# Causal mask of a self-attention: a GpSimd select on the exponentials in place of a mask matmul, and the mask of the maximum pass written first

## The chip, the core and the metric

The kernel runs on one NeuronCore of a Trainium2 chip. Five engines work side by side, each through its own list of instructions in order: TensorE (PE, with its weight load shown as PEld), VectorE (DVE), ScalarE (ACT), GpSimd (POOL) and SyncE (SP), which issues the DMAs. They meet through semaphores: an instruction waits until a counter has reached a value, and raises one when it is done. The metric is the device time of one execution in microseconds. Three runs of the kernel before took 1915.0, 1915.32 and 1919.28 us; the median is 1915.32 us.

## What is computed

Four sequences of 1024 rows of 256 values pass through a decoder layer (self-attention, cross-attention, feed-forward) and then a second cross-attention with a layer norm. The change touches the self-attention only. Cut to that:

```
qkv = x @ qkv_w.T                      # 16 heads of 16
scores = einsum('bhqd,bhkd->bhqk', q, kh) / sqrt(D)
scores = where(allowed_pos, scores, NEG)     # blocks of 64 kept or not
causal = triu(ones((S, S), bool), k=1)
scores = where(causal, -inf, scores)         # no future keys
p = softmax(scores, axis=-1)
out = einsum('bhqk,bhkd->bhqd', p, vh)
```

The softmax of a query needs its largest score over the keys that are not in its future, the exponentials of the scores less that, and their sum.

## The kernel before

After a prologue (operands of the context, the choice of kept blocks, the queries and keys of the first sequence) the program goes through four like stretches, one for each sequence; three are turns of a loop and the fourth is written out. A stretch starts behind a barrier of all engines and has two parts: an attention part, and then the rest of the layers for that sequence, into which the queries, keys and maxima of the next one are woven by a planner. The planner's order holds in the second part alone. The attention part is written out by hand, and all that follows here is in it, but for the maxima of the first four heads, which are made with the same helper in the second part.

The attention part has four groups (g = 0 to 3) of four heads, and each group has 12 steps (s = 0 to 11; `STEPS`, line 84). A step takes one half of the queries (512) and one tile of 128 keys, for four heads. In 8 of the 12 steps, the diagonal ones, the key tile lies inside the half: only the queries from the tile on are computed (512, 384, 256 or 128 of them), and in the first 128 of those the upper triangle is masked. Per step:

- PE, `scores` (lines 990 to 1004): for each head a matmul (L1000) puts keys by queries into one of three banks. In a diagonal step a second matmul (L1003) adds minus 1e30 above the diagonal, by multiplying a mask tile by the identity.
- ACT (L1170): one exponential for each head, from the bank to `probs`. The trace calls that tile U, since it lies in a buffer of that name. `exp_done` counts the exponentials.
- PE, `values` (L1014): for the step before, the four heads' exponentials times the values, added up in a bank of outputs. It waits until the exponentials of its step are done.

In between, PE, DVE and SP prepare the next group's maxima. `max_scores` (line 978) makes 38 tiles for a group (`MAX_TILES`): queries by keys, one bank each (L973 for the scores, L975 for the mask, one mask matmul behind each of the 32 diagonal pieces; a bank holds four pieces of 128 columns, or two of 256, or one). DVE reduces each bank to its row maxima (L1294); there are two banks, so PE waits for DVE before the third tile. `MAX_AT` spreads the tiles over the steps, 38 over the first 8 steps of group 0 and 38 over 12 steps afterwards; group 3 has none. The maxima enter the scores as two more rows of the queries, so that the exponential needs no further input; they get there by a transpose, a copy and two DMAs (L987, L1177, L876, L878).

PE's order in step k is: the scores of three heads, half of the maximum tiles, the scores of the fourth head, `values` of step k-1, the other half of the tiles. Everything on PE is strictly in that order.

POOL has two jobs at the start of a stretch, before the second part needs it. It waits for the DMA of the sequence's rows (`ld_cur`, L866) and adds a bias to them in eight instructions (L932); then it waits for the DMA of a mask of the last cross-attention (`ld_mask`, L871, the sixth that SP issues in the stretch) and turns it into numbers (L934). It then has nothing until the second part's layer norms (L942). All seven DMAs of SP (L866 to L872) are issued at the start of the stretch.

Of the kernel before, what the change touches and what calls it, by code (L numbers as in the profile page):

```python
# [27 lines left out]
ALU = mybir.AluOpType  # L28
# [3 lines left out]
P = 128  # L32
# [11 lines left out]
HALF = 512  # L44
G = 4
# [35 lines left out]
MAX_TILES = max_tiles()  # L81
# [476 lines left out]
def layers(nc, a, scr, out):  # L558
    ctx = ExitStack()
    with ctx:  # L560
# [3 lines left out]
        def sem(n):  # L564
            sems.append(ctx.enter_context(nc.semaphore(n)))
            return sems[-1]
# [18 lines left out]
        mask = sb("mask", [P, P], BF16)  # L585
# [56 lines left out]
        ln_var, ln_rstd, xn_ready = sem("ln_var"), sem("ln_rstd"), sem("xn_ready")  # L642
        xb_ready, b0_ready, b2_ready, y_ready, stored = sem("xb_ready"), sem("b0_ready"), sem("b2_ready"), sem("y_ready"), sem("stored")
        xin_ld = [sem("xin_ld0"), sem("xin_ld1")]
        zeroed = sem("zeroed")
        hi_ready, rest_ready, mid_ready, parts_ready = (sem(n) for n in ("hi_ready", "rest_ready", "mid_ready", "parts_ready"))
        spilled, stacked = [sem("spilled0"), sem("spilled1")], [sem("stacked0"), sem("stacked1")]
        vec = sem("vec")
# [130 lines left out]
        def region(b, self_phase, pre, nb):  # L779
# [71 lines left out]

            groups = range(NG if self_phase else 0)
            all_steps = [(g, s) for g in groups for s in range(NS)]

            with nc.Block(no_gpsimd_drain=True) as block:
                @block.sync
# [70 lines left out]
                def _(pool):  # L927
                    if self_phase:

                        pool.wait_ge(ld_cur, 16)  # L930
                        for t in range(TT):
                            pool.tensor_tensor(cur[:, t, :], cur[:, t, :], rows["bsa"][:], ALU.add).then_inc(xb_ready, 1)  # L932
                        pool.wait_ge(ld_mask, 16)
                        pool.tensor_scalar(mask_rows[0:M, :], mask_in, NEG, None, ALU.mult).then_inc(mask_ready, 1)  # L934
                    if not self_phase:

                        pool.memset(QS[KEEP_ROW:P, :, :].bitcast(F32), 0.0).then_inc(zeroed, 1)
# [24 lines left out]
                def _(pe):  # L962
# [5 lines left out]

                    def max_tile(o, g, m):

                        for hd, i, k0, w, c, diag in MAX_TILES[m][0]:
                            h = g * G + hd
                            last = pe.matmul(o[:, c:c + w], QS[:, h, i * P:(i + 1) * P], KS[:, h, k0:k0 + w], start=True, stop=not diag)  # L973
                            if diag:
                                last = pe.matmul(o[:, c + w - P:c + w], identb[:], mask[:], start=False, stop=True)  # L975
                        return last

                    def max_scores(lo, hi):
# [10 lines left out]

                    def scores(g, s, heads):  # L990

                        hf, j, n0, diag = STEPS[s]
                        if s == 0 and g and heads[0] == 0:
                            pe.wait_ge(m_rows, 16 * g)
                        for hd in heads:
                            n, h = (g * NS + s) * G + hd, g * G + hd
                            if n >= 3:
                                pe.wait_ge(exp_done, n - 2)
                            o = sT_ps[n % 3]
                            last = pe.matmul(o[:, n0:HALF], KS[:, h, j * P:(j + 1) * P], QS[:, h, hf * HALF + n0:(hf + 1) * HALF],  # L1000
                                             start=True, stop=not diag)
                            if diag:
                                last = pe.matmul(o[:, n0:n0 + P], mask[:], identb[:], start=False, stop=True)  # L1003
                            last.then_inc(sT_ready, 1)

                    def values(g, s):

                        hf, j, n0, _ = STEPS[s]
                        k, w = g * NS + s, 2 * g + hf
                        pe.wait_ge(exp_done, G * (k + 1))  # L1010
                        if j == 0 and w >= 2:
                            pe.wait_ge(o_evac, w - 1)
                        for hd in range(G):
# [463 lines left out]
```

## Time and profile before

| | |
|---|---|
| median of three runs | 1915.32 us (1915.0 to 1919.28) |
| the profiled execution, its span | 1916.0 us |
| PE, busy | 1668.4 us (87%), 9738 matmuls |
| DVE, busy | 1034.5 us (54%) |
| ACT, busy | 957.3 us (50%) |
| POOL, busy | 253.7 us (13%) |
| mean granted clock of PE | 0.928 |
| attention parts start (first L1000) | 236.10, 664.93, 1091.86 and 1516.30 us |
| end of the last attention part | 1650.2 us |

The span of the profiled execution is its whole time: the runs' median lies 0.7 us below it. Busy time of PE counts a matmul from its start to its modelled end, and these overlap; what a matmul takes from the engine is the step from its start to the start of the next. An attention part takes about 134 us, four of them about 540 us, or 28% of the span.

### The profile page before, as it was taken

The page shows a single profiled execution, that of the slowest core. Times are in us where ns is not written, and L with a number is a line of the kernel's source. Part 1 is how long each engine was busy: PE and PEld are TensorE (multiplying, and loading weights), DVE is VectorE, ACT ScalarE, POOL GpSimd, SP SyncE. Part 2 cuts the span into 40 slices and gives each one's busy share as a digit, 9 for nine tenths or more (in the row PEclk, how much of TensorE's full clock was granted, in tenths as well). Part 3 has the DMA queues.
Part 4 walks back from the last instruction along what each step waited for, and adds up shares of the span by engine and source line. Part 5 has one row for each costly group of instructions (what it writes and reads, how often), then busy time and mean ns, then how long its engine had stood idle before and what let it go on. Part 6 is the DMA issues. An engine that isn't in the chain of part 4 may idle for free. (4 is left out here: it accounts for less than half of the span.)

```text
span 1916.0 us, 28878 instructions
## 1 busy us (share of the span) xinstructions
PE 1668.4 (87%) x9738; PEld 1118.3 (58%) x9738; DVE 1034.5 (54%) x2072; ACT 957.3 (50%) x2807; POOL 253.7 (13%) x441
## 2 busy tenths in 40 slices
PE   7766599789999799779998799789998899889986
PEld 5553144367887534358886433368886533478875
DVE  4554577175555477176555386176555575345543
ACT  3524056565543256566543256566543266555542
POOL 2011010031111110121111200131110200111111
PEclk9877599899999799899999799899999899889997
DMA  6346420040410110050400200050400300000000
GB/s 214 165 171 136 76 97 2 12 105 8 86 23 6 61 57 2 14 111 1 101 8 9 101 15 3 13 111 1 102 7 9 113 2 3 2 1 1 7 9 9
DMA packets 64439, 94.45 MB, mean 49 GB/s; under 512 B 8215, under 2 KB 58444, under 8 KB 61436
## 3 DMA queue, kind: packets, MB, share of 16 engines
q1 hardware_dynamic: 64294, 92.55, 18.1%
q8 instruction: 86, 1.41, 0.3%
q14 instruction: 59, 0.48, 0.1%
HBM read 59.64 MB, written 32.83 MB: 48 GB/s over the span
## 5 line engine op out<-in xcount | busy, mean ns | idle before, releaser
L1294 DVE TENSOR_REDUCE mxp<-bank 128x1 f32<-128x512 f32 (+3 forms) x608 | 379.1, 659 | 175.2 <-PE bank L975 136.0
L1170 ACT ACTIVATE U<-bank 128x512 f32<-128x512 f32 (+3 forms) x768 | 323.3, 495 | 203.9 <-PE bank L1003 150.7
L1238 ACT ACTIVATE prob<-bank,neg 128x77 f32<-128x77 f32 x1024 | 248.4, 342 | 132.4 <-DVE neg L1381 130.1
L973 PE MATMUL bank<-KS,QS 128*128 128x512 bf16 (+3 forms) x768 | 234.6, 350 | 64.2 <-DMA KS<-scr_parts 35.6
L1000 PE MATMUL bank<-QS,KS 128*128 128x512 bf16 (+3 forms) x768 | 211.3, 334 | 43.3 <-issue 16.9
L1247 ACT COPY probT<-bank 128x512 f32<-128x512 f32 (+1 forms) x192 | 97.9, 521 | 221.3 <-PE bank L1105 220.3
L973 PEld LDWEIGHTS bank<-KS,QS 128*128 128x128 bf16 x768 | 76.6, 102 | 223.3 <-DVE mxp L1294 130.2
L1343 DVE TENSOR_TENSOR cur<-bank,cur 128x256 f32<-128x256 f32 x128 | 54.2, 423 | 269.1 <-PE bank L1055 268.8
L942 POOL TENSOR_SCALAR norms<-norms 128x1 f32<-128x1 f32 x120 | 29.0, 242 | 1262.2 <-DVE norms L1339 1261.6
L1381 DVE TENSOR_REDUCE neg<-bank 128x4 f32<-128x308 f32 x256 | 120.9, 474 | 91.0 <-PE bank L1055 87.9
L1014 PE MATMUL bank<-U,V 128*17 128x512 f32 (+3 forms) x1536 | 160.4, 491 | 0.0
L1055 PE MATMUL bank<-A,x4T 128*128 128x308 f32 x512 | 160.0, 437 | 0.0
L1000 PEld LDWEIGHTS bank<-QS,KS 128*128 128x128 bf16 x768 | 74.0, 99 | 143.0 <-ACT U L1170 74.2
L1055 PE MATMUL bank<-VW,probT 128*128 128x256 f32 x640 | 151.8, 394 | 2.1 <-DVE mxp L1294 1.3
L1105 PE MATMUL bank<-ident,prob 128*128 128x128 f32 x640 | 108.7, 293 | 44.4 <-DVE prob L1392 38.0
L1055 PEld LDWEIGHTS bank<-VW,probT 128*128 128x128 f32 x640 | 126.0, 200 | 24.7 <-ACT probT L1247 5.0
L1105 PEld LDWEIGHTS bank<-ident,prob 128*128 128x128 f32 x640 | 81.9, 150 | 76.2 <-DVE prob L1392 55.8
L1390 DVE TENSOR_REDUCE sum<-prob 128x8 f32<-128x616 f32 x128 | 101.0, 789 | 41.8 <-ACT prob L1238 41.4
L1131 PE MATMUL bank<-U,wf 128*128 128x256 f32 x512 | 122.0, 386 | 0.2 <-ACT U L1186 0.2
L1055 PE MATMUL bank<-wf,hid 128*128 128x256 f32 x512 | 116.1, 380 | 1.6 <-ACT hid L1256 1.6
L1131 PEld LDWEIGHTS bank<-U,wf 128*128 128x128 f32 x512 | 98.6, 195 | 20.6 <-issue 4.5
L1055 PEld LDWEIGHTS bank<-A,x4T 128*128 128x128 f32 x512 | 93.7, 196 | 26.2 <-issue 5.0
(169 smaller groups left out, 2475.5 us busy)
## 6 DMA issues: line engine op xcount, KB each, us to landing
scr_parts<-U SPq DMA_DIRECT2D x32, 384.0 KB, 2.8
QS<-scr_parts SPq DMA_DIRECT2D x32, 256.0 KB, 5.2
KS<-scr_parts SPq DMA_DIRECT2D x32, 256.0 KB, 4.9
cur<-in_x SPq DMA_DIRECT2D x5, 1024.0 KB, 5.9
scr_VW<-c_VW SPq DMA_DIRECT2D x4, 1280.0 KB
VW<-scr_VW SPq DMA_DIRECT2D x4, 1280.0 KB, 13.1
scr_A<-c_A SPq DMA_DIRECT2D x4, 1232.0 KB
A<-scr_A SPq DMA_DIRECT2D x4, 1232.0 KB
```

Of the source, the lines that this page charges most:

```text
L973: last = pe.matmul(o[:, c:c + w], QS[:, h, i * P:(i + 1) * P], KS[:, h, k0:k0 + w], start=True, stop=not diag)
L1000: last = pe.matmul(o[:, n0:HALF], KS[:, h, j * P:(j + 1) * P], QS[:, h, hf * HALF + n0:(hf + 1) * HALF], start=True, stop=not diag)
L1014: last = pe.matmul(o_ps[w % 2][32 * hd:32 * hd + VC, n0:HALF], V[:, j, g * G + hd, :], probs[:, k % 2, hd, n0:HALF], start=j == 0, stop=s ...
L1055: last = pe.matmul(o, l, r, start=i == 0, stop=i == len(pairs) - 1)
L1105: last = pe.transpose(o[:, c % 4 * P:(c % 4 + 1) * P], prob[int(s[2])][:, c * P:(c + 1) * P], ident[:])
L1131: last = pe.matmul(o[:, f % 2 * 2 * P:(f % 2 + 1) * 2 * P], wf1[:, kk, f * P:(f + 1) * P], x3T[:, kk, :], start=kk == 0, stop=kk == KD - 1)
L1170: act.activation(probs[:, k % 2, hd, n0:HALF], sT_ps[n % 3][:, n0:HALF], ACT.Exp).then_inc(exp_done, 1)
L1238: last = act.activation(prob[k][:, h * M:(h + 1) * M], sc_ps[i][:, r * M:(r + 1) * M], ACT.Exp, bias=neg16[:, k, h:h + 1])
L1247: act.copy(probT[:, c0:c1, :].rearrange("p c n -> p (c n)"), o[:, 0:(c1 - c0) * P]).then_inc(free, 1)
L1294: return dve.reduce_max(mxp[:, part, hd:hd + per, i], o[:, 0:per * w].rearrange("p (h n) -> p h n", h=per), AX.X)
L1381: dve.tensor_reduce(neg16[:, int(s[2]), 4 * i:4 * i + 4], sc_ps[i][:, 0:BC].rearrange("p (h m) -> p h m", m=M), AX.X, ALU.max, negate=True ...
L1390: step(dve.reduce_sum(sum16[:, 0:half], x, AX.X))
```

## The change

Two edits. In `scores` the mask matmul goes: the exponentials of future keys are made like the others, and POOL sets them to zero afterwards in `probs` by one select for each diagonal step (four heads, 128 by 128 each). The selects stand in POOL's list behind the bias adds (L932) and the mask's conversion (L934). `values` of a diagonal step waits for its select through a new semaphore, `cut`, as well as for `exp_done`. In `max_tile` the mask goes ahead of the scores: one matmul writes the mask into all diagonal blocks of a bank (its 128 columns read once for each piece), and the score matmuls then add to it where it was written and overwrite elsewhere. There are 22 such banks in a group in place of 32 mask matmuls, with the same number of columns.

```diff
+            cuts = {k: n for n, k in enumerate(k for k, (_, s) in enumerate(all_steps) if STEPS[s][3])}
...
                         pool.tensor_scalar(mask_rows[0:M, :], mask_in, NEG, None, ALU.mult).then_inc(mask_ready, 1)
+                        for k, (g, s) in enumerate(all_steps):
+
+                            if STEPS[s][3]:
+                                n0 = STEPS[s][2]
+                                pool.wait_ge(exp_done, G * (k + 1))
+                                pool.affine_select(out=probs[:, k % 2, :, n0:n0 + P], in_=probs[:, k % 2, :, n0:n0 + P], compare_op=ALU.is_ge, fill=0.0,
+                                                   base=0, pattern=[[0, G], [1, P]], channel_multiplier=-1).then_inc(cut, 1)
...
-                        for hd, i, k0, w, c, diag in MAX_TILES[m][0]:
+                        pieces, _, _, _, per, w = MAX_TILES[m]
+                        diag = pieces[0][-1]
+                        if diag:
+                            pe.matmul(o[:, 0:per * w].rearrange("p (r n) -> p r n", r=per)[:, :, w - P:w], identb[:],
+                                      mask[:].unsqueeze(1).broadcast_to([P, per, P]), start=True, stop=False, skip_group_check=True)
+                        for r, (hd, i, k0, w, c, _) in enumerate(pieces):
                             h = g * G + hd
-                            last = pe.matmul(o[:, c:c + w], QS[:, h, i * P:(i + 1) * P], KS[:, h, k0:k0 + w], start=True, stop=not diag)
-                            if diag:
-                                last = pe.matmul(o[:, c + w - P:c + w], identb[:], mask[:], start=False, stop=True)
+                            last = pe.matmul(o[:, c:c + w], QS[:, h, i * P:(i + 1) * P], KS[:, h, k0:k0 + w], start=not diag, stop=r == per - 1,
+                                             skip_group_check=True)
...
-                            last = pe.matmul(o[:, n0:HALF], KS[:, h, j * P:(j + 1) * P], QS[:, h, hf * HALF + n0:(hf + 1) * HALF],
-                                             start=True, stop=not diag)
-                            if diag:
-                                last = pe.matmul(o[:, n0:n0 + P], mask[:], identb[:], start=False, stop=True)
-                            last.then_inc(sT_ready, 1)
+                            pe.matmul(o[:, n0:HALF], KS[:, h, j * P:(j + 1) * P], QS[:, h, hf * HALF + n0:(hf + 1) * HALF],
+                                      start=True, stop=True).then_inc(sT_ready, 1)
...
                         pe.wait_ge(exp_done, G * (k + 1))
+                        if diag:
+                            pe.wait_ge(cut, cuts[k] + 1)
```

On POOL, at the start of a stretch, the rows before were these (`cur` is the sequence's rows, `hid` the buffer that the mask is loaded into, `norms` the layer norms' statistics):

```order
L926 UNCONDITIONAL_BRANCH
L932 TENSOR_TENSOR cur<-cur,bsa 128x256 x8
L934 TENSOR_SCALAR mask_rows<-hid 77x1024
L942 TENSOR_SCALAR norms<-norms 128x1
L945 TENSOR_TENSOR norms<-norms,expo 128x1
```

At the same place of POOL's list there now stand the 32 selects of the attention part (U holds the exponentials; the line numbers have moved with the edit):

```order
L927 UNCONDITIONAL_BRANCH
L933 TENSOR_TENSOR cur<-cur,bsa 128x256 [waits ld_cur]
L933 TENSOR_TENSOR cur<-cur,bsa 128x256 x7
L935 TENSOR_SCALAR mask_rows<-hid 77x1024 [waits ld_mask]
L941 AFFINE_SELECT U<-U 128x4x128 [waits exp_done] x32
L950 TENSOR_SCALAR norms<-norms 128x1 [waits ln_var]
```

No select can begin before the conversion that waits for `ld_mask` is done, since POOL takes its list in order.

On PE, in the second step of group 0 up to the first `values` of a stretch, the rows before were these (bank0 and bank1 hold the maximum tiles, bank2 to bank4 the scores, bank5 the outputs):

```order
L1000 MATMUL bank3<-QS,KS 128x384 [waits exp_done]
L1003 MATMUL bank3<-identb,mask 128x128
L1000 MATMUL bank4<-QS,KS 128x384 [waits exp_done]
L1003 MATMUL bank4<-identb,mask 128x128
L1000 MATMUL bank2<-QS,KS 128x384 [waits exp_done]
L1003 MATMUL bank2<-identb,mask 128x128
L973 MATMUL bank0<-KS,QS 128x384 [waits mx_free]
L975 MATMUL bank0<-mask,identb 128x128
...
L1014 MATMUL bank5<-U,V 17x512 [waits exp_done]
L1014 MATMUL bank5<-U,V 17x512 x3
```

The same place now (L1012 are the scores, L982 and L986 the mask and the scores of a maximum tile, L1025 the values):

```order
L1012 MATMUL bank3<-QS,KS 128x384 [waits exp_done]
L1012 MATMUL bank4<-QS,KS 128x384 [waits exp_done]
L1012 MATMUL bank2<-QS,KS 128x384 [waits exp_done]
L982 MATMUL bank0<-mask,identb 128x128 [waits mx_free]
L986 MATMUL bank0<-KS,QS 128x384
...
L1025 MATMUL bank5<-U,V 17x512 [waits cut,exp_done]
L1025 MATMUL bank5<-U,V 17x512 x3
L982 MATMUL bank1<-mask,identb 128x128 [waits mx_free]
L986 MATMUL bank1<-KS,QS 128x512
```

The masks of the scores are gone, those of the maximum tiles stand ahead, and the first `values` waits for POOL, with every later row of PE behind it.

## Rows read from the trace of the kernel before

**Rows 1.** Windows: length, busy us of PE, PEld, DVE, ACT, POOL; PEclk; groups 1, 3.
```profile
1549.00:1581.60 32.60, 32.02 (x266) 14.06 (x265) 25.35 (x46) 21.47 (x52) 0.00 (x0) 1.00 0.01 3
1616.60:1650.20 33.60, 28.45 (x237) 9.77 (x229) 2.05 (x6) 23.95 (x62) 0.00 (x0) 1.00 0.01 2
```

**Rows 2.** Chain of waits, shares by line: 1516.3:1549 (group 0), 1549:1581.6 (1), 1616.6:1650.2 (3).
```profile
by line: DVE mxp L1294 34.6%; PE bank L973 22.5%; PE bank L1014 17.1%; PE bank L1000 14.0%; PE bank L975 6.3%; issue 2.7%; PE bank L1003 2.3%; DVE attn L1314 1.3%; DVE rec L1313 0.5%
...
by line: PE bank L973 27.2%; PE bank L1014 26.6%; PE bank L1000 23.6%; DVE mxp L1294 10.0%; PE bank L975 5.0%; PE bank L1003 3.8%; PE bank L1022 1.4%; DVE attn L1314 1.3%; issue 0.8%; DVE rec L1313 0.5%; PE bank L987 0.5%
...
by line: ACT U L1170 27.7%; PE bank L1014 26.2%; PE bank L1000 16.0%; PE bank L1022 5.5%; issue 5.5%; DMA QS<-scr_mrow 5.3%; DMA scr_mrow<-mrow 5.0%; ACT U L845 2.8%; PE bank L1003 2.8%; DVE attn L1314 1.3%; ACT mrow L1177 0.8%; DVE rec L13
```

**Rows 3.** Timeline of POOL, four stretch starts: start, length, engine, line, tiles, idle before.
```profile
241.99 5.51 POOL L932 TENSOR_TENSOR cur<-cur,bsa 128x256 f32<-128x256 f32 x8 [86.64 <-DMA cur<-in_x]
248.81 2.80 POOL L934 TENSOR_SCALAR mask_rows<-hid 77x1024 bf16<-77x1024 uint8 x1 [1.32 <-DMA hid<-in_mask]
...
676.13 2.80 POOL L934 TENSOR_SCALAR mask_rows<-hid 77x1024 bf16<-77x1024 uint8 x1 [3.00 <-DMA hid<-in_mask]
...
1102.13 2.80 POOL L934 TENSOR_SCALAR mask_rows<-hid 77x1024 bf16<-77x1024 uint8 x1 [2.17 <-DMA hid<-in_mask]
...
1529.10 2.80 POOL L934 TENSOR_SCALAR mask_rows<-hid 77x1024 bf16<-77x1024 uint8 x1 [1.46 <-DMA hid<-in_mask]
```

**Rows 4.** Timeline of PE: the first values of each of the four stretches.
```profile
242.90 1.05 PE L1014 MATMUL bank<-U,V 128*17 128x512 f32 x8
...
673.00 1.05 PE L1014 MATMUL bank<-U,V 128*17 128x512 f32 x8
...
1099.93 1.05 PE L1014 MATMUL bank<-U,V 128*17 128x512 f32 x8
...
1523.09 1.05 PE L1014 MATMUL bank<-U,V 128*17 128x512 f32 x8
```

**Rows 5.** Groups by form: busy us, mean ns; selects, POOL's slowest by column, the masks.
```profile
L697 POOL TENSOR_SCALAR_AFFINE_SELECT ident<-ident 128x128 f32<-128x128 f32 x1 | 0.3, 292 | 0.1
L682 POOL TENSOR_SCALAR_AFFINE_SELECT x2T<-x2T 128x1 f32<-128x1 f32 x1 | 0.2, 185 | 0.1
L934 POOL TENSOR_SCALAR mask_rows<-hid 77x1024 bf16<-77x1024 uint8 x4 | 11.2, 2798 | 7.9 <-DMA hid<-in_mask 7.9
L975 PE MATMUL bank<-mask,identb 128*128 128x128 bf16 x512 | 107.2, 234 | 0.0
L1003 PE MATMUL bank<-identb,mask 128*128 128x128 bf16 x512 | 103.6, 223 | 0.0
```

**Rows 6.** Timeline: from DVE's end to POOL's start, a layer norm.
```profile
1858.97 0.18 DVE L1339 BATCH_NORM_AGGREGATE norms<-norms 128x2 f32<-128x6 f32 x1
...
1859.24 0.22 POOL L942 TENSOR_SCALAR norms<-norms 128x1 f32<-128x1 f32 x1 [22.45 <-DVE norms L1339]
```

**Rows 7.** Windows around the start of the fourth stretch, as in Rows 1.
```profile
1510.00:1516.00 6.00, 1.36 (x7) 0.83 (x5) 0.08 (x1) 0.82 (x3) 1.44 (x2) 0.81 0.08 25
...
1518.00:1520.00 2.00, 2.00 (x16) 1.60 (x15) 1.03 (x2) 0.71 (x2) 0.00 (x0) 0.50 0.99 324
1520.00:1522.00 2.00, 1.93 (x16) 1.14 (x15) 1.53 (x4) 1.41 (x4) 0.00 (x0) 0.86 1.08 386
```

**Rows 8.** Timeline of PE and ACT in group 3, one diagonal step and the last.
```profile
1642.33 0.22 PE L1003 MATMUL bank<-identb,mask 128*128 128x128 bf16 x1
1642.39 0.33 PE L1000 MATMUL bank<-QS,KS 128*128 128x384 bf16 x1
...
1642.43 1.64 ACT L1170 ACTIVATE U<-bank 128x384 f32<-128x384 f32 x4 [0.44 <-PE bank L1003]
...
1645.43 0.84 PE L1014 MATMUL bank<-U,V 128*17 128x384 f32 x8
...
1646.58 0.93 ACT L1170 ACTIVATE U<-bank 128x128 f32<-128x128 f32 x4 [0.65 <-PE bank L1003]
...
1647.13 0.85 PE L1014 MATMUL bank<-U,V 128*17 128x256 f32 x16
```

More of the change, by code:

```diff
@@ L644, in layers @@
         xin_ld = [sem("xin_ld0"), sem("xin_ld1")]
-        zeroed = sem("zeroed")
+        zeroed, cut = sem("zeroed"), sem("cut")
         hi_ready, rest_ready, mid_ready, parts_ready = (sem(n) for n in ("hi_ready", "rest_ready", "mid_ready", "parts_ready"))
@@ L990, in scores @@
                     def scores(g, s, heads):
-                        hf, j, n0, diag = STEPS[s]
+                        hf, j, n0, _ = STEPS[s]
                         if s == 0 and g and heads[0] == 0:
@@ L999, in scores @@
                             o = sT_ps[n % 3]
-                            last = pe.matmul(o[:, n0:HALF], KS[:, h, j * P:(j + 1) * P], QS[:, h, hf * HALF + n0:(hf + 1) * HALF],
-                                             start=True, stop=not diag)
-                            if diag:
-                                last = pe.matmul(o[:, n0:n0 + P], mask[:], identb[:], start=False, stop=True)
-                            last.then_inc(sT_ready, 1)
+                            pe.matmul(o[:, n0:HALF], KS[:, h, j * P:(j + 1) * P], QS[:, h, hf * HALF + n0:(hf + 1) * HALF],
+                                      start=True, stop=True).then_inc(sT_ready, 1)
                     def values(g, s):
-                        hf, j, n0, _ = STEPS[s]
+                        hf, j, n0, diag = STEPS[s]
                         k, w = g * NS + s, 2 * g + hf
                         pe.wait_ge(exp_done, G * (k + 1))
+                        if diag:
+                            pe.wait_ge(cut, cuts[k] + 1)
                         if j == 0 and w >= 2:
```

## The prediction

> **What bounds the kernel now.** I read the windows of one attention part first, then the chain of waits inside its groups, then the timeline of POOL and PE at the starts of the four stretches. Outside the attention parts the change moves nothing but the first four heads' maxima, so the question is what about 540 of 1916 us become.
>
> In group 1 PE is at work nearly all of the time (32.0 of 32.6 us) and DVE 25.4; in group 3, which has no maximum tiles, PE is busy 28.5 of 33.6 us and ACT 24.0 [rows 1]. POOL does nothing in either. The chain says who decides: in group 0 DVE's maxima hold a third of it (34.6%), in groups 1 and 2 it runs almost wholly over PE, and in group 3 it alternates between ACT's exponentials and PE [rows 2]. The reader is to see there how little of it is the mask of the scores (L1003): 2.3% of group 0, 3.8% of group 1, 2.8% of group 3. The mean of 223 ns that the groups by form give for one such matmul [rows 5] is its way through the array, most of it beside the next matmul: in the timeline the next score matmul starts 0.06 us after the mask (1642.33, 1642.39) [rows 8]. So the 103.6 us of busy time in that row are about 512 x 0.06 = 31 us of PE's time.
>
> POOL looks free, at 13% of the span, but it is not free when the first select is wanted. In the first stretch it adds the bias from 241.99 to 247.50 us and converts the mask from 248.81 to 251.61, having waited 1.32 us for a DMA in between [rows 3]; the first values start at 242.90 [rows 4]. In all four stretches the conversion ends after PE has reached its first values.
>
> **The change part by part.**
>
> *The wait at the start of each stretch.* The first select stands behind the conversion, and the first values wait for it. The conversion ends at 251.61, 678.93, 1104.93 and 1531.90 us [rows 3], and PE started these values at 242.90, 673.00, 1099.93 and 1523.09 [rows 4]. The differences are 8.71, 5.93, 5.00 and 8.81, together 28.45 us. To each comes the select itself. The trace has selects of 128 columns (292 ns) and of one (185 ns) [rows 5]: 0.84 ns for a column, so for the new one of 4 x 128 columns 185 + 511 x 0.84 = 0.62 us. From DVE's end to POOL's start 0.09 us pass (1859.15 to 1859.24) [rows 6]; ACT to POOL is not in the trace and I take the same. That makes 0.71 us, four times 2.8, and the term 31.3 us. The other work does not run on meanwhile: behind the waiting values on PE stand the rest of the maximum tiles and all later scores, so DVE and ACT run dry, with two tile banks and three score banks filled. The masks that PE no longer has to do before this point only lengthen the wait. The second select is made in the wait too, and from the third on POOL is ahead.
>
> The ends for the select: below, the 292 ns of one 128-column block, if the four blocks cost little more; above, 2.73 ns a column, which POOL's slowest row needs (2798 ns for 1024 columns of L934 [rows 5]), or 1.4 us. I take the value between from the same instruction's two rows.
>
> By the Trainium skill, "GPSIMD Engine Reference", section "Performance pitfalls for Q7 kernels", a compare-and-select body takes 2.03 cycles per element, or 1.03 when unrolled by two. At the 1.2 GHz that the same page gives that is 1.69 or 0.86 ns; the trace's 0.84 agrees with the faster one, and by the slower one an estimate for the select would be 1.05 us and the sum, with 0.43 us more at four starts and four ends, 3.4 us higher.
>
> *PE's clock after that wait.* Before the fourth stretch PE works 1.36 of 6 us (1510 to 1516), and the stretch then starts at the lower of the two clock levels: the granted clock is 0.50 in 1518 to 1520 with PE busy all the time, and back at 0.86 on the mean of the next two [rows 7]. So some 4.3 us from 1516.3 on run at half speed, and up to 2.1 us are lost. The new wait leaves PE without work for 5.7 to 9.5 us, as long or longer, so the same follows it. DVE sets much of the pace of group 0 and hides a part: I take 1.5 us a stretch, 6 us in all, between 0 and 8.4.
>
> The Trainium skill, "TensorE: Matmul & The Clock Gate", section "HAM oscillation — how this bites in real kernels", describes a PE that waits between bursts and starts each one throttled again. The stretch starts above agree with it (0.50); without it the sum would be 6 us less.
>
> *The mask matmuls of the scores.* They are 128 in an attention part. Off the chain that holds them, they are worth at most their share: 2.3% of 32.7 us, 3.8% of 32.6 twice (group 2 taken like group 1) and 2.8% of 33.6 [rows 2], or 0.75 + 1.24 + 1.24 + 0.94 = 4.2 us. When they go, the maxima of DVE are late next. In group 0 DVE already holds the chain, and I count nothing; in groups 1 and 2, where DVE has 7 us of room in 32.6, two thirds (1.65); in group 3 all of it (0.94). That is 2.6, rounded to 2.5 us, in an attention part, or minus 10 us, between minus 4 and minus 17.
>
> *The later selects.* In group 3, ACT ends a step's exponentials at 1642.43 + 1.64 = 1644.07, and the values of that step start at 1645.43 [rows 8]. A select that is ready at 1644.78 is hidden, with 0.65 us to spare; without that cover, beyond 1.3 us, every microsecond of it would count. In the other groups more stands between. The last step has no cover: its exponentials end at 1646.58 + 0.93 = 1647.51, and its values are the second half of the 16 matmuls that start at 1647.13 and take 0.85 us [rows 8], so they begin at about 1647.6, and with the select at 1648.2. I count 0.6 us for that and 0.4 us for the first steps of a group, where the cover is thin: 1 us a stretch, plus 4 us, between 1 and 8.
>
> *The mask of the maximum tiles.* A group keeps its 4096 mask columns, in 22 matmuls instead of 32. PE waits for the bank before the first matmul of a tile and DVE for the last, as now. The trace has no matmul that reads one operand several times or writes separate blocks; at the plain rate it costs nothing either way. If the 128 columns cost more than the 0.06 us of [rows 8], the 107.2 us of L975 [rows 5] show how many there are, not what they take; a half more would be 512 x 0.03 = 15 us on PE, a quarter of them outside the attention parts and a good part beside DVE's reductions. I take zero, between minus 2 and plus 8.
>
> The sum is 31.3 + 6 - 10 + 4 = 31.3 us. It is worked out on the profiled execution, whose span is 1916.0 us; the median of the runs is 1915.3, so 0.7 us apart, and I set it on the median: 1947 us.
>
> **The rivals.**
>
> *A slow select.* If it takes 1.4 us, it is 0.8 us longer at each of the four starts and at the four ends (6 us together), and the cover of 0.65 us in the later steps of group 3 is just used up: about 0.1 us in eight steps and 0.7 at thin places of the other groups, some 3 us a stretch or 12 us. That gives 1947 + 18 = 1965 us. For it speaks that only a flat block of 128 columns stands in the trace, and that POOL's other operations are slower by the column; against it, that the rows of one and of 128 columns are the same instruction [rows 5].
>
> *The start does not wait.* The kernel gets faster if POOL is past its two jobs before PE comes to the first values, 7 us into a stretch: then 37.3 us of the sum fall away and -10 + 4 leave 1909 us. It decides as soon as the conversion of the mask ends before the first values, in other words if the DMA of the mask landed about 9 us earlier or POOL took the select first. Against it: all four stretches show the conversion late, by 5.0 us at least [rows 3, 4], and the selects stand behind it in POOL's list. A half-way case, with starts that wait about 4 us less each, the full 17 us for the masks and no clock loss, would be 1917: no change.
>
> *The selects do not do the masking in the place where I see it*, or PE does not wait for them: then only the masks' gain is left, 1905 us. The order of both engines speaks against it.
>
> **How the numbers follow.** The forecast has 0.70, the slow select 0.20, the fast start (and the missing wait) 0.04, the half-way case 0.03; 0.03 is left for something slower still. The forecast's own range is 1934 to 1960: down with the masks at their full share and less lost to the clock (31.3 + 2 - 17 + 3 = 19), up with a select of 1 us and little gain from the masks. For 8 in 10 I go on to the slow select and a little beyond: 1933 to 1972. A change of 0.3% (5.7 us) is about what a measurement of this kernel can tell from none. Faster has 0.04, within it 0.03, slower 0.93.
>
> **What would show it.** In the profile after, PE should stand still before the first values of every stretch until POOL's first select is done, for 6 to 10 us, with DVE and ACT idle too; the select should take about 0.6 us; the clock should read about 0.5 for some 4 us after the wait; the later values should wait for ACT or nothing, and only the last for POOL; groups 1 to 3 should be shorter by 0.8 to 1.2 us each. The prediction is wrong if the first values start where they did, if the selects take 1.3 us or more, or if groups 1 to 3 are longer than before.

## The result: 28 us slower, and the profile after

On one chip the changed kernel took 1945.26 us (median of four runs, 1939.54 to 1947.14), the kernel before 1917.3 us (1915.0 to 1921.16). The ratio is 1.0138, with a 95% interval of 1.0117 to 1.016. The forecast was 1947. The profiled execution after has a span of 1945.2 us, against 1916.0 before, and a mean granted clock of 0.919 against 0.928.

The page of the kernel after: busy time by engine, the granted clock of PE in 40 slices, and the groups of the new select (L941) and of the values (L1025) with their idle time.

```profile
PE 1637.8 (84%) x8984; PEld 1079.4 (55%) x9066; DVE 1032.9 (53%) x2072; ACT 955.1 (49%) x2807; POOL 335.0 (17%) x569
...
PEclk9877589999999889899999799899999799889997
...
L1025 PE MATMUL bank<-U,V 128*17 128x512 f32 (+3 forms) x1536 | 164.6, 501 | 40.5 <-POOL U L941 39.8
...
L941 POOL TENSOR_SCALAR_AFFINE_SELECT U<-U 128x512 f32<-128x512 f32 x128 | 81.1, 635 | 420.3 <-ACT U L1181 420.0
```

PE is busy 31 us less than before (1668.4 then) and the profiled execution takes 29 us longer: the time went into waiting. The waits of the kernel after name the place (waiting instruction, its releaser: us in all, times, the longest).

```profile
PE bank L1025 <- POOL U L941: 39.8, 8, 10.9
```

Eight waits, two a stretch. The timeline of PE at the start of the first stretch, and of its first values in the other three, shows the long ones.

```profile
244.11 0.33 PE L1012 MATMUL bank<-QS,KS 128*128 128x384 bf16 x1
254.26 1.91 PE L1025 MATMUL bank<-U,V 128*17 128x512 f32 x8 [9.83 <-POOL U L941]
...
687.30 1.91 PE L1025 MATMUL bank<-U,V 128*17 128x512 f32 x8 [8.74 <-POOL U L941]
...
1118.32 1.91 PE L1025 MATMUL bank<-U,V 128*17 128x512 f32 x8 [7.87 <-POOL U L941]
...
1552.71 1.91 PE L1025 MATMUL bank<-U,V 128*17 128x512 f32 x8 [10.94 <-POOL U L941]
```

The four add up to 37.4 us; the other four waits are the ends of the stretches, 0.61 us each. The same eight matmuls took 1.05 us in [rows 4] and take 1.91 now. The timeline of POOL beside them says what they waited for.

```profile
243.68 5.49 POOL L933 TENSOR_TENSOR cur<-cur,bsa 128x256 f32<-128x256 f32 x8 [87.47 <-DMA cur<-in_x]
250.60 2.80 POOL L935 TENSOR_SCALAR mask_rows<-hid 77x1024 bf16<-77x1024 uint8 x1 [1.43 <-DMA hid<-in_mask]
253.47 1.23 POOL L941 TENSOR_SCALAR_AFFINE_SELECT U<-U 128x512 f32<-128x512 f32 x2
260.59 0.64 POOL L941 TENSOR_SCALAR_AFFINE_SELECT U<-U 128x512 f32<-128x512 f32 x1 [5.89 <-ACT U L1181]
```

These are the rows of [rows 3] with the selects behind them: the first two go back to back right after the conversion (253.40 us), and the third already waits for ACT. The windows of the same stretch (columns as in [rows 1]) show the other engines and the clock.

```profile
238.40:244.10 5.70, 5.42 (x25) 2.70 (x25) 3.33 (x6) 3.43 (x7) 0.42 (x1) 0.65 0.88 286
244.10:254.20 10.10, 0.33 (x3) 0.00 (x0) 0.74 (x2) 0.49 (x1) 8.60 (x11) 0.59 0.84 340
254.20:258.20 4.00, 3.94 (x17) 1.26 (x18) 1.29 (x2) 0.54 (x2) 0.50 (x1) 0.50 0.01 4
258.20:260.00 1.80, 1.55 (x9) 0.64 (x8) 1.29 (x2) 0.40 (x2) 0.00 (x0) 0.64 0.00 0
260.00:262.00 2.00, 1.44 (x14) 0.52 (x14) 1.46 (x3) 0.81 (x4) 0.64 (x1) 1.00 0.00 0
```

For ten microseconds PE, DVE and ACT together work 1.6 us and POOL 8.6; then PE is busy for 4 us at a granted clock of 0.50, as it was in [rows 7].

The windows of the last stretch that answer to [rows 1] are aligned with them at the same instruction, the values of the eighth step of group 0, and at the end of the stretch. The windows called groups 1 and 3 there begin 9.2 and 4.8 us ahead of the first scores of these groups (1558.20 and 1621.37 us in the kernel before), so each holds the last steps of the group before as well.

```profile
1579.96:1611.90 31.94, 30.13 (x219) 11.45 (x223) 25.38 (x46) 21.32 (x52) 5.08 (x8) 1.00 0.01 2
1646.00:1679.60 33.60, 26.00 (x194) 7.84 (x189) 2.04 (x6) 23.90 (x62) 6.99 (x11) 1.00 0.01 2
```

PE lost 1.9 and 2.5 us of busy time in them and DVE and ACT next to none. Here group 1 is shorter by 0.7 us only, and the 11 selects of the second window (eight of group 3, three of group 2) lie beside ACT's 23.9 us. The chains of waits of the same two windows, to be held against the second and third row of [rows 2]:

```profile
by line: PE bank L1025 26.3%; PE bank L1012 19.9%; PE bank L986 19.1%; DVE mxp L1305 12.4%; PE bank L982 9.8%; ACT U L1181 6.5%; issue 2.8%; DVE attn L1325 1.4%; PE bank L1033 1.4%; DVE rec L1324 0.6%; PE bank L999 0.5%; ACTq L1180 0.1%
...
by line: ACT U L1181 33.8%; PE bank L1025 23.0%; PE bank L1012 19.9%; issue 6.3%; PE bank L1033 5.5%; another core or an unknown queue 3.9%; ACT U L845 2.8%; POOL U L941 1.9%; DVE attn L1325 1.3%; DVE rec L1324 0.8%; ACT mrow L1188 0.7%; PE
```

POOL is absent from the first window and holds one select (1.9% of 33.6 us, 0.64 us) in the second. That is the end of the stretch, where ACT, POOL and PE read:

```profile
1675.27 0.88 ACT L1181 ACTIVATE U<-bank 128x128 f32<-128x128 f32 x4 [0.54 <-PE bank L1012]
...
1676.22 0.64 POOL L941 TENSOR_SCALAR_AFFINE_SELECT U<-U 128x512 f32<-128x512 f32 x1 [0.78 <-ACT U L1181]
...
1677.00 0.41 PE L1025 MATMUL bank<-U,V 128*17 128x128 f32 x8 [0.61 <-POOL U L941]
```

For all comparisons below the span of each profiled execution is cut at the four stretches: from a stretch's first score matmul to its first values, from there to the end of its last normalisation on DVE (the line of `attn`), and what is left between the stretches. In us, sums of the four:

| kernel | start to first values | first values to end, mean of one | all attention parts | between them |
|---|---|---|---|---|
| before | 29.7 | 127.23 | 538.7 | 1377.3 |
| after | 61.8 | 127.24 | 570.7 | 1374.5 |
| selects first | 26.2 | 125.89 | 529.7 | 1374.9 |
| max masks first, alone | 27.6 | 127.13 | 536.1 | 1371.1 |
| no mask in the scores | 26.0 | 124.72 | 524.8 | 1368.1 |
| the wait, alone | 57.8 | 129.12 | 574.2 | 1381.5 |
| wait kept warm | 60.5 | 125.91 | 564.1 | 1376.0 |
| selects first, twice | 23.9 | 129.00 | 539.9 | 1376.1 |
| selects, old maxima | 60.9 | 127.40 | 570.5 | 1375.1 |
| max masks first, padded | 25.6 | 127.24 | 534.5 | 1375.1 |

The attention parts are 32.0 us longer after than before, and all of that stands ahead of the first values (29.7 to 61.8); from there to the end nothing is lost or gained in sum, and 2.8 us came back elsewhere.

### The profile page after: what moved, and what is told of

It is laid out like the page before. It is cut to its first block and busy times, and to the rows that moved or that the text cites. A ratio compares the mean times of both kernels' runs of the same rounds, so it can differ in the third digit from the quotient of the medians.

```text
span 1945.2 us, 27696 instructions
## 1 busy us (share of the span) xinstructions
PE 1637.8 (84%) x8984; PEld 1079.4 (55%) x9066; DVE 1032.9 (53%) x2072; ACT 955.1 (49%) x2807; POOL 335.0 (17%) x569
## 5 line engine op out<-in xcount | busy, mean ns | idle before, releaser
L1012 PE MATMUL bank<-QS,KS 128*128 128x512 bf16 (+3 forms) x740 | 191.9, 333 | 50.2 <-ACT U L1181 19.1
L986 PE MATMUL bank<-KS,QS 128*128 128x512 bf16 (+3 forms) x714 | 211.7, 352 | 21.0 <-DVE mxp L1305 19.0
L1025 PE MATMUL bank<-U,V 128*17 128x512 f32 (+3 forms) x1536 | 164.6, 501 | 40.5 <-POOL U L941 39.8
L941 POOL TENSOR_SCALAR_AFFINE_SELECT U<-U 128x512 f32<-128x512 f32 x128 | 81.1, 635 | 420.3 <-ACT U L1181 420.0
L1012 PEld LDWEIGHTS bank<-QS,KS 128*128 128x128 bf16 x768 | 69.9, 99 | 145.1 <-ACT U L1181 90.1
L982 PE MATMUL bank<-mask,identb 128*128 128x128 bf16 (+2 forms) x352 | 94.5, 268 | 52.8 <-DMA KS<-scr_parts 38.7
L986 PEld LDWEIGHTS bank<-KS,QS 128*128 128x128 bf16 x768 | 75.6, 104 | 96.5 <-DVE mxp L1305 54.8
L982 PEld LDWEIGHTS bank<-mask,identb 128*128 128x128 bf16 x352 | 35.2, 101 | 160.1 <-DVE mxp L1305 90.8
```

The lines of the kernel that those rows point to most:

```text
L982: pe.matmul(o[:, 0:per * w].rearrange("p (r n) -> p r n", r=per)[:, :, w - P:w], identb[:], mask[:].unsqueeze(1).broadcast_to([P, per, P]) ...
L1025: last = pe.matmul(o_ps[w % 2][32 * hd:32 * hd + VC, n0:HALF], V[:, j, g * G + hd, :], probs[:, k % 2, hd, n0:HALF], start=j == 0, stop=s ...
```

## The experiments

The theory: the selects are nearly free where they have cover, and the kernel is slower because PE's first values of each stretch wait for POOL, which has two other jobs first; the wait also costs PE its clock. The rival: the selects themselves (635 ns, 32 a stretch, a hop to POOL and back) or the new order of the masks cost the time throughout. The first four experiments are measured against the kernel before at 1917.0 us (17 runs), the last four at 1920.18 us (23 runs); across the two sets the ratios are to be compared, not the times.

**The selects taken first.** POOL does the first four selects of a stretch before the bias adds and the conversion.

```diff
-                        pool.wait_ge(ld_cur, 16)
-                        for t in range(TT):
-                            pool.tensor_tensor(cur[:, t, :], cur[:, t, :], rows["bsa"][:], ALU.add).then_inc(xb_ready, 1)
-                        pool.wait_ge(ld_mask, 16)
-                        pool.tensor_scalar(mask_rows[0:M, :], mask_in, NEG, None, ALU.mult).then_inc(mask_ready, 1)
                         for k, (g, s) in enumerate(all_steps):
...
+                            if k == 3:
+                                pool.wait_ge(ld_cur, 16)
...
```

> POOL takes the selects of the first four steps of a stretch before its two jobs (bias adds, mask conversion), which follow behind the fourth select. If the loss is the wait at the start of each stretch, the 31.3 us of that wait and its clock go and what is left is the masks' gain less the thin places: -10 + 4, so about 1909 us, ratio 0.994 to 0.999. If the loss is the selects themselves, spread over all diagonal steps, it stays near 1945 us (1.015). A half of each would be 1925 us.

Measured: 1902.75 us (six runs, 1901.59 to 1906.35), 0.9923 of before, 0.9905 to 0.994. POOL at the start of the first stretch (line numbers have moved: L936 is the select, L941 the adds, L943 the conversion):

```profile
246.53 0.64 POOL L936 TENSOR_SCALAR_AFFINE_SELECT U<-U 128x512 f32<-128x512 f32 x1 [89.23 <-ACT U L1182]
...
256.94 0.64 POOL L936 TENSOR_SCALAR_AFFINE_SELECT U<-U 128x512 f32<-128x512 f32 x1 [2.89 <-ACT U L1182]
257.54 5.51 POOL L941 TENSOR_TENSOR cur<-cur,bsa 128x256 f32<-128x256 f32 x8
263.13 2.81 POOL L943 TENSOR_SCALAR mask_rows<-hid 77x1024 bf16<-77x1024 uint8 x1
```

The two jobs now run 13 to 14 us later and nobody misses them. With every select still in place the loss of 1.4% has become a gain of 0.8%, so the place in POOL's list was the cause, not the selects. Against before 9.0 us of the gain lie in the attention parts (538.7 to 529.7) and 2.4 between them. This is the fastest version that does the whole computation; it beats both kernels.

**The second edit alone.** The kernel before, with one mask matmul per bank ahead of the scores in the maximum pass; the scores as before, and no selects.

```diff
-                        for hd, i, k0, w, c, diag in MAX_TILES[m][0]:
+                        pieces, _, _, _, per, w = MAX_TILES[m]
+                        diag = pieces[0][-1]
+                        if diag:
+                            pe.matmul(o[:, 0:per * w].rearrange("p (r n) -> p r n", r=per)[:, :, w - P:w], identb[:],
...
```

> The kernel before with the second edit alone: the mask of a maximum tile in one matmul ahead of its scores; the masks of the scores stay, no selects. The forecast put this edit at zero: 1916 us, ratio 0.998 to 1.002. If a matmul that reads its 128 columns several times costs more than plain ones, up to 8 us more (1.004); if ten fewer matmuls in a group save something, 1 to 4 us less.

Measured: 1908.22 us (ten runs, 1901.01 to 1916.23), 0.9951, 0.9933 to 0.9969. The attention parts are only 2.6 us shorter; 6.2 us went between them, where the edit touches only the maxima of the next sequence's first four heads. A gain of 9 us was not foreseen, and the last two experiments look into it.

**No mask in the scores at all.** The changed kernel without the selects and the wait for them. It leaves out the zeroing of the future keys, so its output is not that of the layer; it serves to price the masks.

```diff
-                                pool.wait_ge(exp_done, G * (k + 1))
-                                pool.affine_select(out=probs[:, k % 2, :, n0:n0 + P], in_=probs[:, k % 2, :, n0:n0 + P], compare_op=ALU.is_ge, fill=0.0,
...
-                        if diag:
-                            pe.wait_ge(cut, cuts[k] + 1)
```

> The changed kernel without the selects and without PE's wait for them; it leaves out the zeroing of the future keys. It prices the removed mask matmuls by themselves. Forecast: -10 us, so 1906 us, ratio 0.995 (bounds -4 to -17: 0.991 to 0.998). If each of the 512 is worth its 0.06 us of PE, -31 us and 0.984. If DVE and ACT take all of it back, 1916 us.

Measured: 1895.12 us (six runs, 1894.46 to 1899.52), 0.9889, 0.987 to 0.9907. From the first values to the end a stretch takes 124.72 us, against 127.13 with the masks in the scores and the same maxima: 2.4 us a stretch, 9.6 in all, is what these masks cost. The version with the selects first takes 125.89: 1.2 us a stretch more, 4.7 in all. Not all of that is the selects. Three of its stretches take 125.5 to 125.6 us and the second 126.85, with a granted clock of 0.50 from 769 to 771 us, in group 2. By the three, the selects cost 0.85 us a stretch, 3.4 in all, and 0.78 of it lies in group 3: from its first values to the end pass 25.57 us, against 24.79 without selects. Groups 0 and 1 take the same with and without them (38.20 and 31.95 us between the first values of one group and the next). What part the selects had in the lower clock of the second stretch is not shown.

**The wait alone.** The kernel before; PE's first values of a stretch also wait for POOL's conversion.

```diff
                         pe.wait_ge(exp_done, G * (k + 1))
+                        if k == 0:
+                            pe.wait_ge(mask_ready, 1)
```

> The kernel before, with one wait added: PE's first values of a stretch wait until POOL has converted the mask; no select, all masks as before. It prices the wait and PE's clock behind it. Forecast: 28.5 us for the wait and 6 for the clock, 1950 us, ratio 1.018; without a loss to the clock 1944 us (1.015); with the full 2.1 us a stretch 1952 us. If the wait is taken back later in the stretch, 1916 to 1930 us. In the trace the time from the first values to the end of an attention part (127.1 us to 127.4 before) shows the clock's part by itself: 128.6 us if it is 1.5 us.

Measured: 1953.77 us (four runs, 1945.98 to 1957.43), 1.0175, 1.0148 to 1.0202. Not one select runs here, and the loss is that of the change and more. Its first values and the window behind them:

```profile
254.97 1.91 PE L1016 MATMUL bank<-U,V 128*17 128x512 f32 x8 [8.81 <-POOL mask_rows L934]
```

```profile
256.00:258.00 2.00, 2.00 (x12) 0.64 (x6) 0.43 (x1) 0.00 (x0) 0.00 (x0) 0.50 0.00 0
```

The first values come 28.1 us later in sum (57.8 for 29.7), and a stretch from there on takes 129.12 us instead of 127.23 with the same work: 1.9 us each, 7.5 in all. Nearly all of that lies in group 0, where the clock is low: 40.15 to 41.06 us from its first values to those of group 1, against 38.94 before.

**The wait kept warm.** The changed kernel, with 34 matmuls of 512 columns into an unused bank ahead of the first values of a stretch, so that PE works for the greater part of its wait.

```diff
+                        if k == 0:
+                            for _ in range(34):
+                                pe.matmul(tr_ps[:], QS[:, 0, 0:P], KS[:, 0, 0:HALF], start=True, stop=True)
```

> The changed kernel, with 34 more matmuls of 512 columns ahead of the first values of each stretch, into a bank that is free there: PE works through the wait instead of standing still, some 7.3 us of it at full clock. If the clock behind the wait costs what the wait-only kernel showed (128.6 to 129.3 us from the first values to the end instead of 127.1 to 127.4), this kernel is some 6 to 7 us faster than the changed one, 1938 us, ratio 1.010 to 1.012, and the first values take 1.05 us instead of 1.91. If the clock is no part of the loss, it stays at the changed kernel's 1945 us (1.014).

Measured: 1943.49 us (four runs, 1941.83 to 1947.94), 1.0138, 1.011 to 1.0166. By the time alone, nothing was gained. The timeline and the window say otherwise.

```profile
252.37 1.05 PE L1028 MATMUL bank<-U,V 128*17 128x512 f32 x8 [2.85 <-POOL U L941]
```

```profile
252.00:256.00 4.00, 3.10 (x20) 1.02 (x21) 2.16 (x4) 0.94 (x3) 0.81 (x2) 1.00 0.00 0
```

In the first three stretches the clock stays at 1.00 behind the wait and the first values take 1.05 us again. From the first values of group 0 to those of group 1 pass 38.19, 38.19 and 38.20 us, as in the kernel with the selects first (38.20 in all four stretches), where the change took 39.87, 40.08 and 39.79. In the fourth stretch the clock fell all the same, behind the first values, and the time is 38.98 for 39.65:

```profile
1551.00:1553.00 2.00, 2.00 (x14) 0.76 (x7) 0.62 (x2) 0.00 (x0) 0.05 (x1) 0.63 0.00 0
1553.00:1555.00 2.00, 1.75 (x8) 0.69 (x7) 1.58 (x4) 0.94 (x3) 0.00 (x0) 0.52 0.00 0
```

So the clock behind the wait costs the change 1.6 to 1.9 us in each of these three stretches, and 6.6 us in all four against the selects first (39.85 on the mean for 38.20); the wait alone gave 7.5. The time shows nothing of the gain for a reason that lies between the stretches: the spills that are told of below are 1.62, 1.77 and 1.85 us slower here than after the change. Of these 5.2 us the single executions show 1.5 between the stretches (1376.0 for 1374.5), so that part of the account stays open.

**The selects first, each done twice.** The best version, with a second, identical select behind every select; PE waits for both.

```diff
+                                for again in range(2):
+                                    if again:
+                                        pool.wait_ge(cut, 2 * cuts[k] + 1)
+                                    pool.affine_select(out=probs[:, k % 2, :, n0:n0 + P], in_=probs[:, k % 2, :, n0:n0 + P], compare_op=ALU.is_ge, fill=0.0,
...
-                            pe.wait_ge(cut, cuts[k] + 1)
+                            pe.wait_ge(cut, 2 * cuts[k] + 2)
```

> The kernel with the selects first, each select done twice (the second changes nothing), so that a step's select takes about 1.35 us. If the later selects are hidden with some 0.65 us to spare, as the forecast read it, 0.7 us more is paid at the four ends and at the thin places alone: +12 us on the 1903 us of the kernel with single selects, about 1915 us, ratio 0.997 to 1.002. If they are not hidden, 0.7 us in each of 128 steps: +90 us, 1990 us. If the cover is thicker than I read it, +3 us and 0.994.

Measured: 1916.44 us (ten runs, 1914.89 to 1917.74), 0.9983, 0.9967 to 0.9999: by the ratios 0.6%, or 11.5 us, more than with one select each, and 11.4 us between the profiled executions. From the first values to the end a stretch takes 129.00 instead of 125.89, 12.4 us in all. Doubling 32 selects adds 20.3 us of work a stretch (32 x 0.635) and 3.1 us of time. So most of it has cover, and the second half has less than the first (3.1 us against 0.85 a stretch).

**The change without its second edit.** The changed kernel with the maximum pass of before, a mask behind every score.

```diff
-                        if diag:
-                            pe.matmul(o[:, 0:per * w].rearrange("p (r n) -> p r n", r=per)[:, :, w - P:w], identb[:],
...
+                            if diag:
+                                last = pe.matmul(o[:, c + w - P:c + w], identb[:], mask[:], start=False, stop=True)
```

> The changed kernel without its second edit: selects and waits as in it, but the mask of a maximum tile in one matmul behind each piece. It prices the second edit inside the change. The mask-first kernel by itself came out 0.995 against the kernel before, where zero was forecast; its trace shows the spill of the maxima's rows at the end of three stretches landing in 1.7 us instead of 3.1 to 3.4, where an instruction fetch fell into it. If the second edit itself gives that, this kernel is some 5 to 9 us slower than the changed one: 1950 to 1954 us, ratio 1.017 to 1.019, spill at 3.4 us. If it is the number of PE's instructions in a stretch (1629 before, 1589 with the mask first, 1461 in the changed kernel, 1501 here) that moves the fetch, the spill stays at 1.7 us and the time near 1945 to 1948 us. By the forecast's zero, 1945 us.

Measured: 1947.35 us (five runs, 1944.1 to 1949.98), 1.015, 1.0126 to 1.0174. That interval and the change's (1.0117 to 1.016) overlap: inside the change the second edit moves nothing that could be told. Alone it had gained 9 us.

**The second edit alone, with the count made up.** The second edit leaves out 40 PE instructions a stretch. Here 40 matmuls of one column are put back, in group 3, where no maxima are computed.

```diff
+                        if g == NG - 1 and s >= 2:
+                            if s == 2:
+                                pe.wait_ge(mx_free, NMT * (NG - 1))
+                            for _ in range(4):
+                                pe.matmul(mx_ps[0][:, 0:1], QS[:, 0, 0:P], KS[:, 0, 0:1], start=True, stop=True)
```

> The mask-first kernel with 40 matmuls of one column more in group 3 of each stretch, where PE waits for ScalarE, so that a turn of the loop has 1629 PE matmuls and branches as in the kernel before. If the number of instructions decides where the fetch falls, the spill of the maxima's rows takes 3.4 us again at the ends of the loop's turns and the time comes back to 1915 to 1919 us (0.999 to 1.002). If the order of mask and scores itself is what saves time, it stays at 1908 to 1911 us (0.995 to 0.997) with the spill at 1.7 us.

Measured: 1915.42 us (twelve runs, 1908.57 to 1920.72), 0.9976, 0.9958 to 0.9994. By the medians about half of the gain of the second edit is gone again, with its order of masks and scores untouched; but the interval overlaps that of the second edit alone (0.9933 to 0.9969), so the times by themselves hardly tell the two apart. The timeline of the DMA queue of SP at the end of the first turn of the layer loop shows what came back: the spill of the maxima's rows and the read behind it, which waits for the spill to land. Before; the second edit alone; and padded, one below the other:

```profile
653.35 0.49 SPq L876 DMA_DIRECT2D scr_mrow<-mrow  x1
656.79 0.27 SPq L878 DMA_DIRECT2D QS<-scr_mrow  x1
```

```profile
649.14 0.49 SPq L876 DMA_DIRECT2D scr_mrow<-mrow  x1
650.88 0.27 SPq L878 DMA_DIRECT2D QS<-scr_mrow  x1
```

```profile
653.69 0.49 SPq L876 DMA_DIRECT2D scr_mrow<-mrow  x1
656.85 0.27 SPq L878 DMA_DIRECT2D QS<-scr_mrow  x1
```

From spill to read pass 3.44, 1.74 and 3.16 us. The DMA view of the same three stretches of time (queue and kind: packets, MB, share of 16 engines; then the issue, its size and the us to landing), in the same order:

```profile
q1 hardware_dynamic: 80, 0.02, 2.4%
q8 instruction: 1, 0.02, 1.4%
...
scr_mrow<-mrow SPq DMA_DIRECT2D x1, 16.0 KB, 3.4
```

```profile
q1 hardware_dynamic: 80, 0.02, 4.3%
...
scr_mrow<-mrow SPq DMA_DIRECT2D x1, 16.0 KB, 1.7
```

```profile
q1 hardware_dynamic: 80, 0.02, 2.8%
q8 instruction: 1, 0.02, 2.0%
...
scr_mrow<-mrow SPq DMA_DIRECT2D x1, 16.0 KB, 3.1
```

Where the spill is late, one packet of the queue that fetches instructions is moved while it lasts; where it is quick, there is none. This holds throughout: the ten profiled executions have 160 of these spills, 16 each. In twelve of them such a packet of 16 KB starts 0.86 to 1.44 us after the issue, and these are the late ones (3.05 to 3.59 us). In the other 148 none starts in that time, and the read follows after 1.69 to 1.80 us, even where a packet starts 0.22 us before the issue or 1.46 us behind it. The same spill at the three ends of turns where the next stretch needs it:

| kernel | PE instructions less than before, per turn | spill to read, us |
|---|---|---|
| before | 0 | 3.44, 3.26, 3.06 |
| the wait, alone | 0 | 3.49, 3.38, 3.42 |
| max masks first, padded | 0 | 3.16, 3.05, 3.53 |
| max masks first, alone | 40 | 1.74, 1.74, 1.73 |
| selects, old maxima | 128 | 1.74, 1.74, 1.73 |
| wait kept warm | 134 | 3.36, 3.50, 3.59 |
| after, selects first, the same twice, no mask | 168 | 1.73 to 1.74 |

Which masks come first does not decide it: the old order has the quick spill in one kernel, and the new order the slow one in another. How many instructions PE has, and where they stand, moves the fetch into the spill or out of it: two pairs differ, but for one wait in the padded kernel, in nothing else: the second edit alone and padded (40 matmuls more), and after and kept warm (34 more). In both the added matmuls make all three spills late. The count alone does not order the rows (134 less is slow, 128 less quick), and which engine's code is fetched the trace does not say. The quick spill saves 1.70, 1.52 and 1.33 us against before, 4.6 in all, which is about half of the 9 us that the second edit alone gained. The other 4 to 5 us are not settled; the padded kernel, whose spills are as late as before, keeps about as much (0.9976). Ahead of the first values 2.1 us of it are to be seen in the table (29.7 to 27.6), but single executions scatter as much there: with no mask in the scores one start takes 6.0 us and another 7.0, by where the clock rises. That the edit itself gains, in the first four heads' maxima between the stretches, stays possible and was not tested apart.

## Why the prediction came out, step by step

*The wait at the start of each stretch: right in place and size.* Forecast 31.3 us, seen 32.1 (61.8 less 29.7). It was built from two lists, POOL's and PE's [rows 3, 4], and the first selects stand right behind the conversion, as there. The waits of PE are 7.9 to 10.9 us, where 6 to 10 were to be seen. The select takes 635 ns; the estimate was 0.62 us, and the slow rival of 1.4 us is out. With the 185 ns of one column [rows 5] that is (635 - 185) / 511 = 0.88 ns a column. The Trainium skill, "GPSIMD Engine Reference", section "Performance pitfalls for Q7 kernels", has 1.03 cycles per element for the unrolled body, an estimate of 0.86 ns at that page's 1.2 GHz; the trace agrees with it, and not with the 2.03 cycles of the other body.

*The clock behind it: right in mechanism, slightly small.* Forecast 1.5 us a stretch, measured 1.9 with the wait alone and 1.65 (6.6 / 4) for the change against the selects first. The granted clock was 0.50, which is the 1.2 GHz level, for 4 us behind the wait, and 1.00 some 2 us later. The Trainium skill, "TensorE: Matmul & The Clock Gate", section "HAM oscillation — how this bites in real kernels", describes a PE that starts each burst behind a wait throttled again; all four first values after the change (1.91 us for 1.05) agree with it.

*The masks of the scores: right.* Forecast minus 10 us, measured minus 9.6. The shares of the chain [rows 2] gave this; the mean duration of the matmuls [rows 5] would have given ten times as much. In the windows of [rows 2], which begin some microseconds ahead of the groups that they are named for, the split came out too: 0.2 us in the first eight steps of group 0, where nothing was counted, then 0.7, 0.8 and 0.8 us, where 0.8, 0.8 and 0.9 were.

*The later selects: right in sum, not in the split.* Forecast plus 4 us, measured plus 3.4 (4.7 with the stretch in which the clock fell). It was put together from 0.6 us at the last step and 0.4 at the first steps of the groups; measured are 0.78 in group 3 and nothing in groups 0 and 1. The doubled selects, which leave the cover of 0.65 us behind, cost 12.4 more.

*The mask of the maximum tiles: missed.* "I take zero" was the forecast, with a bound of minus 2 on the side of a gain; alone it gained 9 us. The sentence counted what the masks cost PE and DVE inside the attention parts. It left out what 40 PE instructions fewer do elsewhere: with them goes an instruction fetch that had been falling into the spill of 16 KB that the next stretch waits for (a spill of the same line stands on the chain of group 3, as scr_mrow in [rows 2]). Of the 9 us 4.6 are found there; the rest stays open.

*The sum.* In the single profiled executions 32.1 us at the starts, nothing in sum behind the first values, and minus 2.8 between the stretches make 29.2. The terms measured apart explain the nothing: plus 6.6 for the clock, minus 9.6 for the masks, plus 3.4 for the selects and minus 0.4 for the second edit (127.23 to 127.13, four times) make 0.0. Set against the 32.1 us, the forecast's 31.3 had the wait 0.8 and the clock 0.6 too small and the selects 0.6 too large, took 0.4 too much off for the masks, and left out 0.4 that the second edit gains in the attention parts; these errors partly cancel. Between the stretches, where it saw nothing change, 2.8 us came back; the quick spills would account for 4.6. That the forecast lay within 2 us of the measured time is in part luck, since what went on there could have been more: the other kernels differ from before by 9.2 us less to 4.2 us more in that part, in single executions.

*One sign failed.* Groups 1 to 3 were to be "shorter by 0.8 to 1.2 us each". On the mean of the four stretches the first values of groups 1 and 2 stand 31.93 us apart for 32.63 before, those of groups 2 and 3 29.91 for 30.23, and group 3 takes 25.55 from there to its end for 25.44. So groups 1 and 2 are shorter by 0.7 and 0.3 us and group 3 is 0.1 longer. The sign counted the masks' gain (25.44 to 24.79 in group 3 with no mask in the scores) and not the cost of the selects there (24.79 to 25.57 with the selects first), which the sum had counted.

## What to carry to other kernels

Work handed to an idle engine stands behind what is already in that engine's list: read the list at the moment when the first piece is needed, and put the new work ahead of jobs that nobody is waiting for; here that turned a loss of 1.4% into a gain of 0.8%. Read what a removed instruction is worth from its share of the chain of waits, not from its mean duration. And when an edit gains or loses where it changes nothing, look for an instruction fetch in the transfers on the path before explaining it by the edit.

## What was unexpected of the hardware

The read behind a spill of 16 KB starts 1.73 to 1.74 us after it in one program and 3.05 to 3.59 us after it in another, with the same lines around it. In each of the twelve late ones a packet of 16 KB from the queue of instructions starts 0.86 to 1.44 us after the issue; in none of the 148 others. Forty one-column matmuls, put in 285 to 306 us ahead of that spill in the same turn, are enough to bring it about. Behind each of the eight waits of the change and of the wait alone (5.4 to 10.9 us) PE works 3 to 5 us at a granted clock of 0.50, which costs, beside the wait itself, 1.65 to 1.9 us of the time on the mean.
